# Layer-1 weights staged and split on other engines, joined constants, and feed-forward blocks issued in halves, with 64 filler matmuls

**Profiler page.** The page is one execution under the profiler, slowest core; times in us unless marked ns, Lnnn a source line. Parts: engine busy times, 40 slices in busy tenths (PEclk is TensorE's granted clock), DMA queues, the critical chain, the costliest instruction groups (busy, mean ns, idle before and its releaser), DMA issues.

```text
span 197.0 us, 4060 instructions; the slowest of 8 cores (192.3 to 197.0 us)
## 1 busy us (share of the span) xinstructions
PE 183.2 (93%) x1529; PEld 155.0 (79%) x1538; DVE 132.4 (67%) x321; ACT 89.6 (45%) x196; POOL 80.6 (41%) x85
## 2 busy tenths in 40 slices
PE   7889987999999999999899996999999999999993
PEld 2487853597658599999898954769689999999992
DVE  2499999853584248767879737648664978566451
ACT  2256792099618945242356743040643232433330
POOL 3179597004944790100531699100052331342341
PEclk9999995799999999999999999589999999999999
DMA  4997317200070034000111350000000000001001
GB/s 106 240 267 228 87 39 201 80 5 3 2 213 28 0 94 149 2 3 0 51 51 63 83 159 2 0 0 3 0 0 3 0 2 3 0 0 57 0 0 53
DMA packets 6846, 11.21 MB, mean 57 GB/s; under 512 B 1382, under 2 KB 4268, under 8 KB 6828
## 3 DMA queue, kind: packets, MB, share of 16 engines
q1 hardware_dynamic: 6684, 10.25, 18.7%
q0 software_dynamic: 144, 0.72, 1.3%
HBM read 10.44 MB, written 0.52 MB: 56 GB/s over the span
## 4 chain that ended last, share of the span: by engine, by line
PE 59%; DVE 17%; issue 5%; ACT 3%; POOL 3%; POOLq 0%; DVEq 0%; ACTq 0%
PE bank L745 7%; PE bank L747 6%; PE bank L746 6%; PE bank L187 5%; PE bank L814 4%; PE bank L816 3%; PE bank L815 3%; PE bank L407 3%; PE bank L363 3%; PE bank L335 3%; DVE x_norm L213 3%; PE bank L389 3%; PE bank L349 2%; PE bank L392 2%; DVE negm L550 2%
## 5 line engine op out<-in xcount | busy, mean ns | idle before, releaser
L745 PE MATMUL bank<-xT_hi,wff_hi 128*128 128x256 f32 x152 | 43.7, 288 | 0.0
L746 PE MATMUL bank<-xT_lo,wff_hi 128*128 128x256 f32 x152 | 43.0, 283 | 0.0
L747 PE MATMUL bank<-xT_hi,wff_lo 128*128 128x256 f32 x152 | 42.9, 283 | 0.0
L254 POOL TENSOR_TENSOR wff_lo<-wstage,wff_hi 128x768 fp32r<-128x768 f32 x19 | 35.4, 1881 | 11.8 <-ACT wff_hi L250 11.7
L745 PEld LDWEIGHTS bank<-xT_hi,wff_hi 128*128 128x128 f32 x152 | 29.1, 191 | 0.6 <-ACT prob L508 0.2
L746 PEld LDWEIGHTS bank<-xT_lo,wff_hi 128*128 128x128 f32 x152 | 29.1, 191 | 0.0
L747 PEld LDWEIGHTS bank<-xT_hi,wff_lo 128*128 128x128 f32 x152 | 29.1, 191 | 0.0
L802 POOL TENSOR_TENSOR h_lo<-late,h_hi 128x256 fp32r<-128x256 f32 x22 | 16.2, 741 | 28.0 <-ACT h_hi L779 27.9
L770 ACT ACTIVATE late<-bank 128x256 f32<-128x256 f32 x38 | 14.4, 382 | 28.2 <-PE bank L747 28.1
L779 ACT CAST h_hi<-late 128x256 fp32r<-128x256 f32 x38 | 15.4, 405 | 24.7 <-DVE late L797 14.3
L187 PE MATMUL bank<-idle_operand 128*128 128x512 bf16 x77 | 24.2, 449 | 1.7 <-DVE idle_operand L1284 1.0
(11 more groups left out here) (132 smaller groups left out, 380.7 us busy)
## 6 DMA issues: line engine op xcount, KB each, us to landing
wstage<-w_moe SPq DMA_DIRECT2D x11, 384.0 KB, 3.7
wstage<-w_ff SPq DMA_DIRECT2D x8, 384.0 KB, 3.7
prob<-wqkv SPq DMA_DIRECT2D x3, 256.0 KB, 6.9
sel<-c_sel POOLq DMA_DIRECT2D x1, 704.0 KB, 6.0
x_res<-x_in SPq DMA_DIRECT2D x2, 256.0 KB, 4.8
out<-x_res SPq DMA_DIRECT2D x2, 256.0 KB, 3.0
prob<-wo SPq DMA_DIRECT2D x1, 256.0 KB, 4.8
late<-wq SPq DMA_DIRECT2D x1, 256.0 KB
```

The source lines that it names most:

```text
L254: nc.gpsimd.tensor_tensor(wff_lo[:, slot_of(n), :], wstage[:, n % STAGES, :], wff_hi[:, slot_of(n), :].bitcast(F32), ALU.subtract).then_in ...
L745: pe.matmul(o, wh, xh, start=(c == 0), stop=False)
L746: pe.matmul(o, wh, xl, start=False, stop=False)
L747: mm = pe.matmul(o, wl, xh, start=False, stop=(c == NC - 1))
```

**Old kernel.**

| what | value |
| --- | --- |
| time, median of 3 runs | 198.7 us (197.93 to 199.78) |
| the profiled execution's own time | 198.67 us |
| span of its slowest core, core 6 | 197.0 us |
| spans of the cores | 192.3 to 197.0 us |
| mean granted TensorE clock of that core | 0.965 |
| busy: TensorE, VectorE, ScalarE, GpSimd | 183.2, 132.4, 89.6, 80.6 us |
| DMA | 6846 packets, 11.21 MB, 4268 of them under 2 KB |

**Task.**

```python
x = x + _L0_attn_ref(_layernorm(x), wq, wk, wv, wo)            # 16 heads, RoPE, causal
x = x + _L0_ffn_ref(_layernorm(x), w_gate_up, w_down)          # silu(gate) * up, 1024 wide
x = x + _L1_attn_ref(_layernorm(x), Wq, bq, Wk, bk, Wv, bv, Wo, bo)
x = x + _L1_ffn_ref(_layernorm(x), Wg, W1, W2, W3)             # 8 experts of 176, top 2
...
# _L0_attn_ref, and _L1_attn_ref with biases and the scores summed over the 4 queries of a group
attn = jax.nn.softmax(scores + causal, axis=-1)
out = jnp.einsum('bhqk,bkhd->bqhd', attn, v).reshape(B, S, E)
return out @ wo
...
# _L1_attn_ref
scores = jnp.einsum('bhgnd,bhsd->bhns', qg, k) * (1.0 / jnp.sqrt(jnp.float32(d)))
...
# _L1_ffn_ref
for e in range(E):
    h = jax.nn.silu(jnp.einsum('btd,hd->bth', x, W1[e])) * jnp.einsum('btd,hd->bth', x, W2[e])
    y = y + w[..., e:e + 1] * jnp.einsum('bth,dh->btd', h, W3[e])
```

**Patch.** The inputs are laid out on the host so that one load brings what several brought: all constants are one tensor `c_all`, the layer-0 attention weights come by row of partitions, and the layer-1 loads fall from ten to five (keys, values and gate joined, both bias rows in one). The layer-1 weights are staged so that the casts (`layer1_hi`) run on ScalarE and the subtractions (`layer1_lo`) on GpSimd, where both ran on VectorE; the first two `rope_sum` move from GpSimd to VectorE. `ln_apply` and `pe_up` are cut in halves that are placed one by one. The orders of the calls on all four engines are written anew: in layer 0's attention the transposes of the second sequence and their copies stand between the first sequence's masks, rows and maxima, and the program issues 64 fillers where it issued 84. `w_ff0`, `w_moe` and the arithmetic are as they were, and `ln_scale_m` and `act_ln` are defined but not called.

```diff
@@ -207,11 +203,29 @@
             pool.wait_ge(S.ln_rs, 2 * s + 1)
             nc.gpsimd.tensor_tensor(rs[:, w], rs[:, w], half[:, w], ALU.pow).then_inc(S.ln_rs, 1)
 
-        def ln_apply(dve, S, s):
+        def ln_scale_m(pool, S, s):
+
+            w = slice(NT * s, NT * s + NT)
+            pool.wait_ge(S.ln_mv, NT * s + NT)
+            plain(pool)
+            nc.gpsimd.tensor_scalar(rs[:, w], mv[:, w, 1], EPS, None, ALU.add).then_inc(S.ln_rs, 1)
+            pool.wait_ge(S.ln_rs, 3 * s + 1)
+            nc.gpsimd.tensor_tensor(rs[:, w], rs[:, w], half[:, w], ALU.pow).then_inc(S.ln_rs, 1)
+            pool.wait_ge(S.ln_rs, 3 * s + 2)
+            nc.gpsimd.scalar_tensor_tensor(out=nmr[:, w], in0=mv[:, w, 0], scalar=-1.0, in1=rs[:, w],
+                                           op0=ALU.mult, op1=ALU.mult).then_inc(S.ln_rs, 1)
+
+        def act_ln(act, S, s):
+            act.wait_ge(S.ln_rs, 3 * s + 3)
+            for j in range(NT * s, NT * s + NT):
+                nc.scalar.activation(xn[:, j, :], x[:, j, :], ACT.Identity, bias=nmr[:, j:j + 1],
+                                     scale=rs[:, j:j + 1]).then_inc(S.xn, 1)
+
+        def ln_apply(dve, S, s, k):
             dve.wait_ge(S.ln_rs, 2 * s + 2)
-            for j in range(NT * s, NT * s + NT):
-                nc.vector.tensor_scalar(xn[:, j, :], x[:, j, :], mv[:, j, 0:1], rs[:, j:j + 1],
-                                        ALU.subtract, ALU.mult).then_inc(S.xn, 1)
+            j = NT * s + k
+            nc.vector.tensor_scalar(xn[:, j, :], x[:, j, :], mv[:, j, 0:1], rs[:, j:j + 1],
+                                    ALU.subtract, ALU.mult).then_inc(S.xn, 1)
 
...
@@ -494,8 +508,11 @@
                 pg = A.prob_buffer(s, g)
                 act.wait_ge(S.main_ps[u % 2], (U * s + u) // 2 + 1)
                 if L == 0 and s == 0 and u == 0:
-                    act.wait_ge(setup.lo1, 1)
+                    act.wait_ge(setup.sum1, 1)
                     act.wait_ge(S.dup_lo, 4)
+                if L == 0 and s == 0 and u == 6:
+                    act.wait_ge(setup.w_lo, 4)
+                    act.wait_ge(setup.lo1, 2)
                 if L == 0 and s and u % 6 < 2:
                     act.wait_ge(S.av, g + 1)
...
-            def pe_up(pe, s, m, bank):
-                if m == 0:
+            def pe_up(pe, s, m, n, bank):
+
+                if m == 0 and n == 0:
                     pe.wait_ge(S.xT_lo, s + 1)
-                if s == 0:
+                if s == 0 and n == 0:
                     pe.wait_ge(wf.lo, first + m + 1)
                 slot = slot_of(first + m)
-                for n in range(2):
-                    o = ps[bank][:, n * T:(n + 1) * T]
-                    for c in range(NC):
-                        c0 = (n * NC + c) * P
-                        wh, wl = (w[:, slot, c0:c0 + P] for w in (wff_hi, wff_lo))
-                        xh, xl = (t[:, s, c * T:(c + 1) * T] for t in (xT_hi, xT_lo))
-                        pe.matmul(o, wh, xh, start=(c == 0), stop=False)
-                        pe.matmul(o, wh, xl, start=False, stop=False)
-                        mm = pe.matmul(o, wl, xh, start=False, stop=(c == NC - 1))
-                mm.then_inc(S.up_ps, 1)
+                o = ps[bank][:, n * T:(n + 1) * T]
+                for c in range(NC):
+                    c0 = (n * NC + c) * P
+                    wh, wl = (w[:, slot, c0:c0 + P] for w in (wff_hi, wff_lo))
+                    xh, xl = (t[:, s, c * T:(c + 1) * T] for t in (xT_hi, xT_lo))
+                    pe.matmul(o, wh, xh, start=(c == 0), stop=False)
+                    pe.matmul(o, wh, xl, start=False, stop=False)
+                    mm = pe.matmul(o, wl, xh, start=False, stop=(c == NC - 1))
+                if n:
+                    mm.then_inc(S.up_ps, 1)
 
             def pe_w(pe, s, m, bank):
...
                                     bias_raw[:, 0:E].rearrange("p (k g d) -> p k d g", k=4, g=4),
                                     axis=AX.X, op=ALU.add).then_inc(setup.sum1, 1)
 
-        def layer1_hi(dve):
-            dve.wait_ge(setup.sum1, 1)
-
-            dve.wait_ge(A0.qk_ps, NSEQ * A0.A.RB)
-            dve.wait_ge(A0.v_ps, NSEQ)
-            for dst, src in zip(layer1_parts(wat_hi), (q_sum[:, :, :], raw_kv, raw_o)):
-                nc.vector.tensor_copy(dst, src)
-            nc.vector.tensor_copy(wg_hi[:, :], gate_raw[:, :])
-            for dst, src in zip(bias_parts(0, P), (bq_sum[:, :], bias_raw[:, E:E + P], bias_raw[:, E + P:2 * E + P])):
-                cp = nc.vector.tensor_copy(dst, src)
-            cp.then_inc(setup.hi1, 1)
-
-        def layer1_lo(dve):
-            dve.wait_ge(setup.hi1, 1)
-            for dst, src, hi in zip(layer1_parts(wat_lo), (q_sum[:, :, :], raw_kv, raw_o), layer1_parts(wat_hi)):
-                nc.vector.tensor_tensor(dst, src, hi.bitcast(F32), ALU.subtract)
-            nc.vector.tensor_tensor(wg_lo[:, :], gate_raw[:, :], wg_hi[:, :].bitcast(F32), ALU.subtract)
-
-            for dst, src in zip(bias_parts(32, 64), (bq_sum[32:64, :], bias_raw[32:64, E:E + P],
-                                                 bias_raw[32:64, E + P:2 * E + P])):
-                lo = nc.vector.tensor_tensor(dst, src, dst.bitcast(F32), ALU.subtract)
-            lo.then_inc(setup.lo1, 1)
-
...
+        def layer1_hi(act):
+
+            act.wait_ge(setup.sum1, 1)
+            act.wait_ge(A0.qk_ps, NSEQ * A0.A.RB)
+            act.wait_ge(A0.v_ps, NSEQ)
+            for dst, src in zip(layer1_parts(wat_hi), (stage1[:, :, 0:NK1], stage1_o)):
+                nc.scalar.copy(dst, src)
+            nc.scalar.copy(bias[:, :], bias_cols).then_inc(setup.hi1, 1)
+
+        def layer1_lo(pool):
+
+            pool.wait_ge(setup.hi1, 1)
+            for dst, src, hi in zip(layer1_parts(wat_lo), (stage1[:, :, 0:NK1], stage1_o), layer1_parts(wat_hi)):
+                sub = nc.gpsimd.tensor_tensor(dst, src, hi.bitcast(F32), ALU.subtract)
+            sub.then_inc(setup.lo1, 1)
+            pool.wait_ge(setup.lo1, 1)
+            low = bias[32:64, :]
+            nc.gpsimd.tensor_tensor(low, bias_cols[32:64, :], low.bitcast(F32), ALU.subtract).then_inc(setup.lo1, 1)
+            pool.wait_ge(setup.lo1, 2)
 
 
...
-            x_v = x_in.rearrange("b (j p) e -> p (b j) e", p=P)
-            wqkv_v = wqkv0.rearrange("(c p) n -> p c n", p=P)
-            sp.dma_start(x[:, 0:NT, :], x_v[:, 0:NT, :]).then_inc(setup.x_in[0], 16)
-            sp.dma_start(ident[:, :], c_ident).then_inc(setup.ident, 16)
-            sp.dma_start(w0_part(raw0, 0), wqkv_v[:, :, 0:E]).then_inc(setup.w_raw[0], 16)
-            sp.dma_start(x[:, NT:, :], x_v[:, NT:, :]).then_inc(setup.x_in[1], 16)
-            for b in (1, 2):
-                sp.dma_start(w0_part(raw0, b), wqkv_v[:, :, b * E:(b + 1) * E]).then_inc(setup.w_raw[b], 16)
-            for dst, src in ((cos, c_cos), (sin, c_sin)):
-                sp.dma_start(dst[:, :, :], src).then_inc(setup.const, 16)
-            sp.dma_start(wstage[:, STAGES - 1, 0:P], c_mask).then_inc(setup.const, 16)
-            sp.dma_start(pickcol[:, :], c_pick).then_inc(setup.const, 16)
-            sp.dma_start(tri[:, :, :], c_tri).then_inc(setup.const, 16)
-            sp.dma_start(w0_part(raw0, 3), wo0.rearrange("(c p) n -> p c n", p=P)).then_inc(setup.w_raw[3], 16)
-            for n in range(STAGES - 1):
+            sp.dma_start(x[:, 0:NT, :], x_in[:, 0:NT, :]).then_inc(setup.x_in[0], 16)
+            sp.dma_start(consts[:, :], c_all).then_inc(setup.const, 16)
+            sp.dma_start(w0_part(raw0, 0), w_at0[:, 0, :, :]).then_inc(setup.w_raw[0], 16)
+            sp.dma_start(w0_part(raw0, 1), w_at0[:, 1, :, :]).then_inc(setup.w_raw[1], 16)
+            sp.dma_start(x[:, NT:, :], x_in[:, NT:, :]).then_inc(setup.x_in[1], 16)
+            for b in (2, 3):
+                sp.dma_start(w0_part(raw0, b), w_at0[:, b, :, :]).then_inc(setup.w_raw[b], 16)
+            weights_in(sp, 0)
+            sp.dma_start(raw_q, wq1).then_inc(setup.raw1, 16)
+            sp.dma_start(stage1[:, :, 4 * HD:NK1], w_kvg1).then_inc(setup.raw1, 16)
+            sp.dma_start(stage1_o, wo1).then_inc(setup.raw1, 16)
+            sp.wait_ge(setup.bias_zero, 1)
+            sp.dma_start(bias_raw[0:33:32, 0:E], bq1).then_inc(setup.raw1, 16)
+            sp.dma_start(bias_raw[0:33:32, E + 4 * HD:2 * E + 12 * HD], bkvo1).then_inc(setup.raw1, 16)
+            weights_in(sp, 1)
+            weights_in(sp, 2)
+            for n in range(STAGES, PIECES0 + PIECES1):
...
                 weights_in(sp, n)
-            sp.dma_start(raw_q, wq1.rearrange("(c p) n -> p c n", p=P)).then_inc(setup.raw1, 16)
-            sp.dma_start(raw_kv, wkv1.rearrange("(c p) n -> p c n", p=P)).then_inc(setup.raw1, 16)
-            sp.dma_start(raw_o, wo1).then_inc(setup.raw1, 16)
-            sp.dma_start(gate_raw[:, :].rearrange("p (c n) -> p c n", c=NC),
...
```

(267 more changed lines are left out.)

996 lines of the change are left out of this document (472 added, 524 removed).

**Estimate beforehand.** Time was taken as lost where TensorE has too little to do, the first 45 us (VectorE carrying the chain) and around 120 us. 4.5 + 2.5 + 0.5 - 1 us off 198.7 gave 192.2, with up-block halves 191.8 us; range 187.0 to 197.0 us.

**Outcome.** New time over old: 0.9524, so faster.

The changed kernel takes 189.24 us (median of four runs, 189.15 to 189.30) against 198.52 us for the kernel before (197.93 to 199.78): a ratio of 0.9524 with a 95% interval of 0.9466 to 0.9582, or 9.3 us less. The profiled execution took 189.21 us; the span of its slowest core, core 5, is 187.5 us, and the cores lie between 183.9 and 187.5 us. In some executions the cores of one die run at a lower granted clock and take some per cent longer; the ratios here leave such executions out.

What follows compares the result with a forecast made beforehand.

Steps and rivals of the forecast that it cites:

- The second half gets nothing: Second half of the kernel: TensorE full at full clock (10.00 of 10 us busy, 160 to 170 us), so no gain.
- this dip: Clock granted at 0.66 from 120 to 130 us: follows a tail the new order keeps, 25 fillers for 28; no gain.
- 4.5 us off VectorE's chain: Front: layer-1 casts go to ScalarE, subtractions to GpSimd, two rotary sums (1.3 us) come to VectorE; 4.5 us less.
- 2.5 us from ScalarE's idle stretch: Second-sequence copies move into ScalarE's idle stretch, 30 to 40 us, relieving its full 40 to 45 us; 2.5 us less.
- less some wait: 1 us taken back from the gains for waits that a shifted order opens elsewhere.
- 0.5 us from fewer loads: Start of the kernel: fewer loads with longer rows save 0.5 us.
- The halves of the up blocks: Up blocks cut in finer halves: may give a little, taking the forecast from 192.2 to 191.8 us.
- the terms of the front (6.5 us net): Gains of 4.5 us (VectorE), 2.5 us (ScalarE) and 0.5 us (loads), 7.5 us together, less 1 us for waits.

**Why the range was right and the sum behind it wrong.**

**The main cause.** The change wins 9.3 us, and most of it where layer 0's second feed-forward runs into layer 1. With the old order put back from that point on, all else changed, the kernel took 197.62 us (ratio to the kernel before 0.9916, 0.9876 to 0.9957) where the whole change takes 189.24 us (0.9524, 0.9466 to 0.9582). So 3.9% of the 4.8%, about 7.8 us, is the new order of the late part, and 0.8%, 1.7 us, is everything ahead of it. (Taken from the times alone the late part is worth 8.4 us.) It saves in two ways.

- *The order, about 6 us.* Cores whose granted clock was 1.00 throughout took 189.7 to 190.2 us with the old late order and take 183.9 to 184.2 us with the new. Of this 5.0 us fall behind the second feed-forward residual (79.4 us to the end with the old order, 74.4 us with the new, on a core that keeps the clock there). The trace shows what is different there; which single move earns how much was not tested. In the old order all blocks of layer 0 were done, and TensorE had only short pieces of the first sequence's attention output between its fillers; then it stood idle for 1.9 us for the second sequence's norm, and only behind the residual that followed, 9.3 us behind the feed-forward residual, could the norm for the experts start, under 11 more fillers. In the new order the first sequence's attention runs among layer 0's last up and down blocks, its residual follows the feed-forward residual by 1.8 us, and the two norms are applied one right after the other, under 15 and 6 fillers.
- *The clock, about 2.5 us.* Behind that idle stretch the granted clock fell from 1.00 to 0.50, that is from 2.4 to 1.2 GHz, and read 0.66 to 0.83 over 120 to 130 us, on five of eight cores of the kernel before and on seven of eight with the new front and the old late order. The new order keeps 1.00 there on all cores. With ten idle matmuls added to the old order in that one wait, the kernel fell from 197.62 to 195.14 us. The Trainium skill, "TensorE: Matmul & The Clock Gate" (Part 1: The HAM clock gate), has the clock at one of two levels, half or full, by how busy TensorE has been; the rows agree, with 0.50 from 122 to 128 us on one of these cores and 1.00 ahead of it. The wait alone does not decide it: two of the eight cores of the kernel before had 1.93 us idle there and kept 1.00, and with the wait filled four cores still showed a shorter dip later. What else decides stays open.

**"The second half gets nothing": this step failed.** The prediction read 10.00 of 10 us busy at 160 to 170 us and took the whole of the second half for full. But in the kernel before, 120 to 130 us was in the same table with 8.44 of 10 us busy at a clock of 0.66, and part of that busy time was fillers: 3.06 us of it by their own rows. Busy is not useful where fillers are counted. The prediction named this dip and left it in place because the number of fillers around it hardly changed (25 for 28); what changed was what stood between them.

**"4.5 us off VectorE's chain": right in kind, and too large for the casts alone.** The casts that left VectorE took 5.4 us, and the two rotary sums that came to it were counted at 1.3 us; that makes 4.1 and not 4.5 us. With casts and subtractions moved and nothing else, the kernel before wins about 2.9 us (196.00 us against 199.43 us, ratio 0.9857, 0.9782 to 0.9932), a part of which may be the dip of the clock at 30 to 40 us that went with them. VectorE's first row maximum then starts at 27.01 us for 29.65 us, and VectorE waits 2.74 us for TensorE's score rows: behind one limit stood the next, only 2.6 us further down. In the whole change the first maximum starts at 24.87 us on the best core, 4.2 us ahead of the best core before (29.04 us), but at 28.53 us on the slowest.

**"2.5 us from ScalarE's idle stretch": seen, and then half given back.** The copies did move into that stretch, and the exponentials of the second sequence start at 52.93 us on the slowest core where they started at 59.22 us. At layer 0's first attention residual the lead is 4.5 us on the slowest cores and 6.5 us between two cores without a dip (60.71 and 54.16 us), with the same work done: 4.5 and 2.5 us, less some wait, is what was forecast up to here. But at layer 0's last residual the lead is down to 1.3 us on the slowest cores and 3.4 us on the undisturbed ones. In between TensorE waits 2.3 us for layer norms on the undisturbed core after, against 1.1 us before. The rest of what was given back was not taken apart.

**"0.5 us from fewer loads": the wrong sign.** The first layer-0 weights came later, not earlier. Their cast starts at 6.0 to 7.5 us on all cores of the kernel before, and at 9.3 to 9.6 us on four of the eight cores after; the five further kernels profiled with the new loads show the same, on four to six cores each. The new order makes this delay worse: the first norm's second half stands on VectorE behind a subtraction that needs those weights, so that TensorE's first transposes begin at 11.37 us on the slowest core where they began at 7.11 us. TensorE is idle for 4.24 us, five of eight cores then run at a granted clock near 0.5 for some 5 us, and end 1.5 to 3.6 us behind the best. With the norm ahead of the subtraction the kernel took 188.39 us, 0.9 us less, which is not clear of noise; with twelve fillers more in front it took 189.56 us, no less than before. Which part of the new loads delays the weights (the 200 KB of constants ahead of them where 64 KB stood, the order, or the rows) was not tested.

**The halves of the up blocks** were given 0.4 us. Joined again, the kernel takes 191.35 us, 2.1 us more by the times and 1.4 us by the ratios. The likely reason is that a half block of 0.72 us (six matmuls at 0.12 us) fits a wait that a whole one overshoots. This sum is not added to the ones above, as it is a part of them.

So the terms of the front (6.5 us net) came to 1.7 us at the end, and a part that was given nothing brought 7.8 us. The forecast time, 191.8 us, was near the measured 189.2 us by luck: two errors cancel.

**What to carry to other kernels.**

Take the fillers out of the busy time before calling an engine full; a stretch with fillers and a lowered clock is where a new order can win, even if its digit is a nine. When a cost is taken off a chain, look for the engine that would have ended the wait next, and count only up to there. With several cores the time is that of the unluckiest one, so a fix of the clock must reach all of them. Where loads are joined, look at when the first bytes that work waits for arrive, on every core.
